# A second pair of banks, counts by ScalarE and sums by GpSimd in overlapped attention

**Profile.** One profiled execution on the slowest core, in us unless ns is written; L12 is line 12 of the kernel. 1 busy time (PEld: TensorE's weight loads), 2 busy tenths in 40 slices (PEclk: granted clock), 3 DMA queues, 4 the chain that ended last, 5 costly groups with the idle time before them and its releaser, 6 DMA issues.

```text
span 1761.6 us, 24200 instructions
## 1 busy us (share of the span) xinstructions
PE 1501.4 (85%) x8186; PEld 718.2 (41%) x8186; DVE 1259.8 (72%) x2202; ACT 752.6 (43%) x1316; POOL 459.7 (26%) x438
## 2 busy tenths in 40 slices
PE   2178687891999999389989999998899999999998
PEld 1044344450565556113323233223444544544544
DVE  6987768737789996599988887864665555555555
ACT  5263535223455554237667777773222222222221
POOL 4212111100576774521000000000223323223222
PEclk7589898996999999679999999999999999999999
DMA  5211212114465554575200202117000000000000
GB/s 172 74 44 45 78 39 81 48 37 129 140 188 181 177 183 138 140 122 111 49 13 12 49 0 47 32 26 143 1 1 0 24 0 0 24 0 0 24 12 13
DMA packets 115030, 114.29 MB, mean 65 GB/s; under 512 B 59448, under 2 KB 87352, under 8 KB 114944
## 3 DMA queue, kind: packets, MB, share of 16 engines
q1 hardware_dynamic: 108896, 94.10, 19.8%
q0 software_dynamic: 5760, 18.88, 3.9%
q10 hardware_dynamic: 288, 0.20, 0.0%
HBM read 59.53 MB, written 31.46 MB: 52 GB/s over the span
## 4 chain that ended last, share of the span: by engine, by line
PE 63%; DVE 21%; issue 5%; ACT 5%; POOL 3%; DMA 2%; SPq 0%; DVEq 0%; ACTq 0%; POOLq 0%
PE PS L1982 18%; PE PS L829 11%; PE PS L2005 9%; PE PS L1445 5%; PE PS L844 5%; PE PS L1434 4%; DVE WORK L1573 4%; PE PS L1425 4%; PE PS L1995 2%; ACT BIG L1343 1%; POOL WORK L1831 1%; DVE WORK L559 1%; PE PS L837 1%; DVE WORK L581 1%; PE PS L819 1%
## 5 line engine op out<-in xcount | busy, mean ns | idle before, releaser
L1982 PE MATMUL PS<-BIG 128*128 128x512 f16 x1536 | 342.5, 383 | 10.3 <-DVE BIG L2060 4.6
L1573 DVE TENSOR_REDUCE WORK<-PS 128x2 f32<-128x1024 f32 x256 | 304.3, 1217 | 47.5 <-PE PS L1425 46.9
L1343 ACT ACTIVATE BIG<-PS 128x512 f32<-128x512 f32 x512 | 278.8, 598 | 102.1 <-PE PS L1434 101.7
L1982 PEld LDWEIGHTS PS<-BIG 128*128 128x128 f16 x1536 | 151.5, 99 | 192.6 <-issue 11.8
L1425 PE MATMUL PS<-BIG 128*128 128x512 f16 x512 | 201.4, 401 | 25.1 <-DVE WORK L1573 17.1
L1434 PE MATMUL PS<-BIG 128*128 128x512 f16 x512 | 196.2, 386 | 7.6 <-ACT BIG L1343 3.0
L829 PE MATMUL PS<-BIG,WORK 128*128 (+1 forms) x1152 | 183.1, 316 | 15.2 <-DVE WORK L864 12.6
L2005 PE MATMUL PS<-BIG 128*128 128x512 f16 x768 | 173.8, 379 | 1.8 <-DVE BIG L2080 1.8
L1918 ACT ACTIVATE WORK<-PS 128x512 f32<-128x512 f32 x64 | 38.2, 597 | 308.3 <-PE PS L1982 308.3
L2060 DVE SCALAR_TENSOR_TENSOR BIG<-PS,WORK 128x512 f32<-128x512 f32 x64 | 44.1, 690 | 142.2 <-ACT WORK L1918 142.2
L829 PEld LDWEIGHTS PS<-BIG,WORK 128*128 128x128 f16 x1152 | 111.3, 99 | 78.5 <-issue 20.0
(11 more groups left out here) (244 smaller groups left out, 2211.3 us busy)
## 6 DMA issues: line engine op xcount, KB each, us to landing
wdq_scratch<-WORK SPq DMA_DIRECT2D x48, 256.0 KB, 2.3
WORK<-in_L_ffn_w_dram SPq DMA_DIRECT2D x32, 352.0 KB, 3.6
y_scratch<-WORK SPq DMA_DIRECT2D x40, 256.0 KB, 2.1
BIG<-BIG SPq DMA_DIRECT2D x96, 64.0 KB, 2.3
X<-in_x_dram SPq DMA_DIRECT2D x4, 1024.0 KB, 9.1
WORK<-in_L_ffn_w_dram SPq DMA_DIRECT2D x16, 256.0 KB, 3.0
WORK<-in_L_ffn_gate_w_dram SPq DMA_DIRECT2D x16, 256.0 KB, 3.5
WORK<-in_L_ffn_up_w_dram SPq DMA_DIRECT2D x16, 256.0 KB, 3.0
```

What stands on the lines that cost most here:

```text
L1343: nc.scalar.activation(PB[:, tp, 2 * h + j, :], BBANK[j], ACT.Exp, scale=SOFT_SCALE).then_inc(exp_ok, 1)
L1573: v.tensor_reduce(MXU[:, g % 2, c:c + 2], APAIR[h % 2], AX_X, ALU.max, negate=True).then_inc(max_ok, 1)
L1982: ins = nc.tensor.matmul(bank[b], fxT[:, p, a, k * P:(k + 1) * P], w[:, c, l, k, :], start=(i == 0), stop=(i == 3 * KD - 1))
```

**Timings so far.**

| What | us |
|---|---|
| median of three runs | 1758.28 |
| profiled execution, its own time | 1763.13 |
| its span in the trace | 1761.6 |
| TensorE / VectorE / ScalarE / GpSimd busy in the span | 1501.4 / 1259.8 / 752.6 / 459.7 |
| 31 to 96 (adjacency of batch 0): TensorE / VectorE / ScalarE busy | 12.38 / 57.47 / 24.79 |
| 96 to 173 (overlapped batch 1) | 63.44 / 60.10 / 38.82 |
| 173 to 260 (overlapped batch 2) | 67.17 / 64.86 / 39.33 |
| 260 to 347 (overlapped batch 3) | 66.84 / 71.16 / 34.77 |
| 347 to 397 (shared expert of the last batch) | 47.43 / 17.92 / 13.37 |

**Task.**

```python
x = x + tanh(g_xattn[0]) * adjacency(ctx_512, layernorm(x), Wq, Wk, gamma_raw)
x = x + tanh(g_ffn[0])   * moe(layernorm(x), gate_w, w1, w3, w2, sw1, sw3, sw2)
...                                   # then attention over ctx_512 and a quantized FFN

def adjacency(h, adj_raw, Wq, Wk, gamma_raw):
    sim = einsum('bhnd,bhmd->bnm', Q, K) / (sqrt(d) * H)
    k = max(1, int(n * 0.3))                              # 153 of 512
    threshold = top_k(sim, k)[0][:, :, -1:]
    A = sigmoid(sim) * (sim >= threshold)
    A = (A + swapaxes(A, -1, -2)) * 0.5
    return (1 - sigmoid(gamma_raw)) * adj_raw + sigmoid(gamma_raw) * A

shared = silu(x @ sw1) * (x @ sw3) @ sw2                  # 704 wide, two halves of 352
```

**Modification.**

- The gate and up matmuls of halves 1 and 3 of an overlapped batch write attention's banks 2 and 4. In halves 1 to 4 (in the last batch 1 to 7) TensorE transposes the product of the half before behind, and no longer ahead of, the gate and up matmuls.
- The trials' counts move to ScalarE: the sum of sign(threshold - similarity) over 512 elements, with the row's threshold as bias and an accumulator for the sum. Batch 0 leaves two of its four tiles with VectorE. ScalarE makes the counts of trial i behind the silu of half i and ahead of that half's sigmoids.
- GpSimd multiplies the sigmoids by the gate and adds the batch's own similarities to x; VectorE is left with one addition for each tile, that of the transposed ones.
- Where a batch begins, the rows of the next tile are normalised and transposed ahead of the last two down products, and the four similarity matmuls are laid between these; before, they stood ahead of them, on the batch before. The statistics of the similarities come behind the first tile's low half.

```diff
             def counts(b, n):
+                act.wait_ge(th_ok, b * TRIES + (n + 1))
+                rows = counted_rows(b)              # b == 0: tiles 2 and 3, else all four
+                for i, r in enumerate(rows):
+                    done = counted(b, n) + i
+                    if n or i >= 2:
+                        act.wait_ge(cnt_ok, done - 1)
+                    nc.scalar.activation(signs[b > 0][:, i % 2, :], sim[:, r, :], ACT.Sign, bias=th_try[:, r:r + 1],
+                                         scale=-1.0, accum_out=tally[n % 2][:, r:r + 1]).then_inc(cnt_ok, 1)
...
                 for i in range(2 * R):              # a_scalar, overlapped batch b
                     t, h, u = t0 + i // 2, i % 2, 2 * t0 + i
-                    if i > 0:
+                    if i > 0 and i not in BEHIND[b]:
                         act_thi(act, SH, NEAR, 1 - h, u - 1)
-                    act_sil(act, SH, NEAR, h, u, 0)
+                    act_sil(act, SH, NEAR, h, u, pair_of(b, i))
+                    if i in BEHIND[b]:
+                        act_thi(act, SH, NEAR, 1 - h, u - 1)
+                    if i < TRIES:
+                        counts(b, i)
                     if h == 0 and t + 1 < t0 + R:
                         act_hi(act, SH, NEAR, (t + 1) % 2, t + 1)
                     if i < 2:
                         sigmoids(b, (2 * i, 2 * i + 1))
...
+        BEHIND = [()] + [range(1, R + 1)] * (B - 1) + [range(1, 2 * R)]
+
+        def pair_of(b, i):
+
+            return i % 2 if b == B or i <= R else 0
...
                 if b > 1:                           # a_tensor, where batch b begins
                     turn_hidden(2 * t0 - 1)
+                turn_rows(t0)
+                if b > 1:
                     finish(2 * t0 - 2)
+                    if b < B:
+                        similarities(b, (0, 1))
                     finish(2 * t0 - 1)
-                turn_rows(t0)
+                    if b < B:
+                        similarities(b, (2, 3))
...
-                    if i > 0:
+                    if i > 0 and i not in BEHIND[b]:
                         turn_hidden(u - 1)
+                    if b < B and i == 1:
+                        pe.wait_ge(sim_sb, b * R + R)
                     pe.wait_ge(SH.tx_lo, t + 1)
-                    pe_hg(SH, near(t), t % 2, E - 2 + h, 0 if b < B else h)
+                    pe_hg(SH, near(t), t % 2, E - 2 + h, pair_of(b, i))
+                    if i in BEHIND[b]:
+                        turn_hidden(u - 1)
...
-            def search_step(n):
-                for r in range(R):
-                    link(v.tensor_scalar(topw, sim[:, r, :], th_try[:, r:r + 1], None, ALU.is_ge, ALU.add,
-                                         accum_out=count[:, r:r + 1]))
+            def search_step(b, n):
+                now, last = tally[n % 2], tally[1 - n % 2]
+                dve.wait_ge(th_ok, b * TRIES + (n + 1))
+                if b == 0:
+                    for r in range(R // 2):
+                        link(v.tensor_scalar(topw, sim[:, r, :], th_try[:, r:r + 1], None, ALU.is_ge, ALU.add,
+                                             accum_out=rank[:, r:r + 1]))
+                    link(v.tensor_scalar(now[:, 0:R // 2], rank[:, 0:R // 2], -2.0, float(S), ALU.mult, ALU.add))
+                dve.wait_ge(cnt_ok, counted(b, n) + len(counted_rows(b)))
...
+            def own_similarities(b):                # a_gpsimd
+                for r in range(R):
+                    xt = X[:, b * R + r, :]
+                    pool.wait_ge(xmix, b * R + (r + 1))
+                    pool.wait_ge(adj_ok, b * R + (r + 1))
+                    nc.gpsimd.tensor_tensor(xt, sim[:, r, :], xt, ALU.add).then_inc(own_ok, 1)
...
             def mix(b, rows):                       # a_vector, b > 0
-                    link(v.scalar_tensor_tensor(xt, sim[:, r, :], GATES[:, 6:7], xt, ALU.mult, ALU.add))
-                    v.scalar_tensor_tensor(xt, ABANKS[r % 2], GATES[:, 6:7], xt, ALU.mult, ALU.add).then_inc(x1_ok, 1)
+                        dve.wait_ge(own_ok, (2 * b - 1) * R + (r + 1))
+                        v.tensor_tensor(xt, ABANKS[r % 2], xt, ALU.add).then_inc(x1_ok, 1)
...
                 enter(t0)                           # a_vector, overlapped batch b
-                search_start(b)
-                dve_lo(dve, SH, NEAR, t0 % 2, t0)
-                search_step(0)
-                half(u, t0, 0)
-                search_step(1)
-                half(u + 1, t0, 0)
-                search_step(2)
-                half(u + 2, t0, 0)
+                dve_lo(dve, SH, NEAR, t0 % 2, t0)
+                norm(t0 + 1)
+                if t0:
+                    y_in(t0 - 1)
+                search_start(b)
+                half(u, t0, pair_of(b, 0))
+                search_step(b, 0)
+                half(u + 1, t0, pair_of(b, 1))
+                search_step(b, 1)
+                half(u + 2, t0, pair_of(b, 2))
+                search_step(b, 2)
                 window((0, 1))
```

More of the change, by code:

```diff
@@ L95, in build @@
         ctx_in = sem("ctx_in")
-        wqk_in = sem("wqk_in")
         gates_in = sem("gates_in")
@@ L116, in build @@
         topw = carve(WORK, "topw", 20480, [P, S])
+        signs = [carve(WORK, f"signs{i}", at, [P, 2, S], F16) for i, at in enumerate((16384, 20480))]
         sig = [carve(WORK, f"sig{r}", at, [P, S]) for r, at in enumerate((16384, 18432, 22528, 24576))]
@@ L137, in build, with counted_rows, counted @@
         TRIES = 3
+        tally = (count0, count1)
+        def counted_rows(b):
+            return range(R // 2, R) if b == 0 else range(R)
+        def counted(b, n):
+            return n * (R // 2) if b == 0 else TRIES * (R // 2) + ((b - 1) * TRIES + n) * R
         SIM_SCALE = 1.0 / (float(C // 4) ** 0.5 * 4)
@@ L147, in build @@
         sig_sb = sem("sig_sb")
+        th_ok = sem("th_ok")
+        cnt_ok = sem("cnt_ok")
+        own_ok = sem("own_ok")
         xmix = sem("xmix")
@@ L250, in fast_lo, with lo_chunk @@
                                                ALU.mult, ALU.subtract).then_inc(split_l, 1)
+        def lo_chunk(pool, n, slot, j):
+            pool.wait_ge(split_h, n * NCH + (j + 1))
+            nc.gpsimd.tensor_tensor(chunk_dst(j, slot, 1), chunk_stage(j), chunk_dst(j, slot, 0),
+                                    ALU.subtract).then_inc(split_l, 1)
         def split_lo(pool, n, slot):
             for j in range(NCH):
-                pool.wait_ge(split_h, n * NCH + (j + 1))
-                nc.gpsimd.tensor_tensor(chunk_dst(j, slot, 1), chunk_stage(j), chunk_dst(j, slot, 0),
-                                        ALU.subtract).then_inc(split_l, 1)
+                lo_chunk(pool, n, slot, j)
         def expert_src(e):
@@ L270, in a_sync @@
         def a_sync(sp):
-            sp.dma_start(wqk[:, 0, :], wq).then_inc(wqk_in, 16)
-            sp.dma_start(wqk[:, 1, :], wk).then_inc(wqk_in, 16)
+            sp.dma_start(wqk[:, 0, :], wq).then_inc(ctx_in, 16)
+            sp.dma_start(wqk[:, 1, :], wk).then_inc(ctx_in, 16)
             sp.dma_start(ctx_tok, ctx_rows).then_inc(ctx_in, 16)
@@ L301, in a_gpsimd, with gains @@
             link = Chain(pool, pool_chain)
+            def gains(b):
+                for r in range(R):
+                    pool.wait_ge(sig_sb, b * R + (r + 1))
+                    nc.gpsimd.tensor_scalar(sig[r], sig[r], GATES[:, 6:7], None, ALU.mult).then_inc(own_ok, 1)
+            def own_similarities(b):
+                for r in range(R):
+                    xt = X[:, b * R + r, :]
+                    pool.wait_ge(xmix, b * R + (r + 1))
+                    pool.wait_ge(adj_ok, b * R + (r + 1))
+                    nc.gpsimd.tensor_tensor(xt, sim[:, r, :], xt, ALU.add).then_inc(own_ok, 1)
             link(nc.gpsimd.memset(ident[:, :], 0.0))
@@ L307, in a_gpsimd @@
                 split_lo(pool, h, E - 2 + h)
-            for e in range(LATE):
-                split_lo(pool, 2 + e, e)
+            for t in range(TT - R):
+                for i, (n, e, j) in enumerate(early_chunks(t)):
+                    if (t % R, i) == (1, 0):
+                        gains(t // R + 1)
+                    if (t % R, i) == (2, 1):
+                        own_similarities(t // R + 1)
+                    lo_chunk(pool, n, e, j)
             pool.wait_ge(split_l, 7 * NCH)
@@ L329, in head, with similar @@
                     nc.scalar.activation(dst, ABANKS[i], ACT.Copy).then_inc(qk_sb, 1)
+            def similar(b):
                 for r in range(R):
@@ L337, in sigmoids, with counts @@
                     nc.scalar.activation(sig[r], sim[:, r, :], ACT.Sigmoid, scale=SIM_SCALE).then_inc(sig_sb, 1)
+            def counts(b, n):
+                act.wait_ge(th_ok, b * TRIES + (n + 1))
[6 more added lines that the diff above has]
+                                         scale=-1.0, accum_out=tally[n % 2][:, r:r + 1]).then_inc(cnt_ok, 1)
             def mixes(b, rows):
@@ L345, in a_scalar @@
```

(121 more changed lines are left out.)

**Predicted.** TensorE bounds each overlapped batch's tail, so relieving VectorE pays only in entry and search. Batches 1 to 3 +10 us, batch 0 about -4, last batch about -5: sum +1 to +2, forecast 1760 us, range 1735 to 1777.

**Outcome.** Change in run time: +0.52%.

The changed kernel takes 1768.63 us (median of 10 runs), the kernel before on the same chip 1758.43 us (10 runs): ratio 1.0052, 95% interval [1.0038, 1.0066], so it is slower by about 9 us.

A forecast was written before the change was run, and what follows sets the result against it.

The forecast's parts named there:

- three sides: Whole kernel against the one before: faster by over 0.2% (chance 0.36), within 0.2% (0.24), slower (0.40).
- search longer by 9 us in each batch: Overlapped batches, first gate and up matmuls to picked threshold: ScalarE's queued counts, about 10 us, lengthen it by about 9.
- entry shorter by 7 us in each batch: Overlapped batches' start: 5 us off by moved statistics and hidden similarities, 2 more by faster first matmuls; batch 1 about 3.
- The 2 us more for the first 24 matmuls: Part of the entry's 7 us: these matmuls, at 6.38 us, need no longer start at a lowered clock.
- batch 0 shorter by 4 us: Batch 0's trials: VectorE's counts are halved, about -4 us.
- last batch shorter by 5 us: Last batch: two hidden round trips of silu, product and transposes, about 1.6 us each, and the row transposes: about -5.
- GpSimd's additions save nothing: Tail of an overlapped batch, about 32 us bounded by TensorE: moving additions from VectorE to GpSimd saves nothing there.
- The other side: Overlapped batches: TensorE keeps the high clock, idle ScalarE absorbs counts; some 10 us less each, about 1722 (faster: chance 0.36).

**Why the prediction held in its main term and missed in the entry's.**

The forecast was 1760 us, from 1735 to 1777, nearly no change with slower as the likeliest of the three sides; 1768.63 us was measured, 0.5% slower, inside the range.

**The main cause.** Moving the trials into ScalarE's queue, each behind its half, makes each overlapped batch's search longer than the rest of the change saves. ScalarE already went silu, table load, sigmoids, split of weights, table load, silu; the change puts four counts of 0.71 us behind each of three silus, and VectorE moves the threshold only when they are done. From a batch's first gate and up matmuls to its first window of maxima it took 25.7, 27.3 and 25.7 us before and 32.9, 37.0 and 31.1 us after. With the counts given back to VectorE and each trial again ahead of its half, all else as changed, it took 25.0, 27.5 and 27.4 us and the kernel 1740.05 us (ratio 0.9890 [0.9863, 0.9916]). With ScalarE counting but trials ahead it was 1760.45 us, with VectorE counting behind the halves 1756.72 us: engine and place are each enough to lose 17 to 20 us of the 28. Of the 19 us gained when both are undone, 10 come from batch 0, where ScalarE keeps half of the counts.

**Term: search longer by 9 us in each batch.** Measured +7.2, +9.7, +5.4 us, 22.3 for 27. The mechanism is as forecast, the sizes are not. In batch 1 of the changed kernel VectorE's largest waits are for what ScalarE does only behind the counts of a trial.

```profile
DVE BIG L960 <- ACT BIG L947: 9.5, 2, 5.4
DVE BIG L951 <- ACT BIG L939: 4.8, 2, 2.6
DVE WORK L637 <- ACT WORK L384: 1.9, 1, 1.9
```

The prediction put a count at 0.85 us and the twelve at 10; they come every 0.71 us, 8.5 us together, as the read of the accumulator overlaps its neighbours. Nearly all of that shows: with every count made twice, 8.4 us more a batch, the way to the first window grew by 7.3 to 8.2 us. The prediction had the trial's place behind the half in one clause (the first count no longer runs under the first matmuls; the third trial's arithmetic stands ahead of the windows) and priced the arithmetic at 2 us. This was too little. From the third silu to the first window it takes 9.7, 9.7 and 8.6 us for 2.6, 2.1 and 2.6 before; in batch 2 the third trial's counts are 2.8 of it and the arithmetic 4.4 (211.07 to 215.46), about 2 of these by short operations of VectorE that last longer beside GpSimd. Alone, with VectorE counting, the place costs 17 us in the kernel's time, in part by such meetings too.

**Term: entry shorter by 7 us in each batch. This is the step that failed.** From the last gate and up matmuls of one batch to the first of the next, batch 2 went from 17.7 to 15.9 us and batch 3 from 18.1 to 14.7: 1.8 and 3.3 us, not 5; the entry to the last batch grew from 8.9 to 11.4 us. The similarities do lie between the down products now, but the first transposes have moved ahead of both and wait for the reciprocal root of the variance, a string of 128 x 4 operations on VectorE. In the timeline of the changed kernel (start, us, engine, line) some of them last longer beside GpSimd's split, 2.2, 2.6 and 1.0 us in the three entries, 0.1 at most before:

```profile
164.31 0.16 DVE L177 TENSOR_TENSOR NEWT<-NEWT 128x4 f32<-128x4 f32 x1
...
164.61 2.64 POOL L267 TENSOR_TENSOR BIG<-WORK,BIG 128x704 f16<-128x704 f32 x2 [5.64 <-ACT BIG L251]
164.70 1.46 DVE L176 TENSOR_TENSOR NEWT<-RSTD 128x4 f32<-128x4 f32 x1
...
166.19 1.08 DVE L177 TENSOR_TENSOR NEWT<-NEWT 128x4 f32<-128x4 f32 x1
```

The 2 us more for the first 24 matmuls were counted on top, though they lie inside the search that had been priced already. They did get faster, 6.38 to 3.60 us, but in batch 2 the lowered clock had moved ahead of them. TensorE stands idle for 2.2 us ahead of those first transposes, and in batch 2 the down product behind them ran at a granted clock of 0.56 and took 3.69 us; in batch 3 the same nine matmuls ran at 1.00 (the two lines are of the chain of waits after):

```profile
169.44 3.69 PE PS L931 x9
...
263.70 2.10 PE PS L931 x9
```

This makes the difference between the two entries. In the profiles of the changed kernel and of the six made from it, the entries of batches 2 and 3 took 14.2 to 14.7 us in the five cases where this product had the full clock and 15.8 to 16.3 us in the nine where it had not. That the stretched operations and the clock make up all that is missing is not shown by a run of its own.

**Term: batch 0 shorter by 4 us.** Its trials went from 23.5 to 10.7 us. The halved counts are 4.4 us of 12.8; 8.0 are short operations of VectorE that had lasted longer beside GpSimd's splits and no longer do, which the forecast did not have. ScalarE, busy with counts, starts these splits later (GpSimd's first at 45.8 instead of 32.7 us), out of the trials' way. VectorE's operations up to the next projections then meet them and give 4.2 us back. With the entry of batch 1, forecast at 3 us, the first overlapped matmuls came 10.0 us earlier for 7 forecast.

**Term: last batch shorter by 5 us.** The two round trips of silu, product and transposes are gone from the chain, and from its first gate and up matmuls on the last batch is 1.9 us shorter. The new order gives part back at the end, where the last down product but one waits 3.3 us for the last silu and what VectorE does behind it (398.45 to 401.75), for 0.9 us before. And the entry, which the forecast had shortened too, is the one that grew by 2.5.

**The sum.** The forecast's terms add up to +1 us, and the profiles show +6.5. The three searches came out 4.7 us under the forecast and batch 0 with the entry behind it 3.0 under; the entries of batches 2 and 3 came out 8.9 over and the last batch with its entry 5.6 over. These misses cancel in part, so that the total lay this near is in part luck.

**GpSimd's additions save nothing.** As forecast: with VectorE adding them again the kernel took 1765.91 us, ratio 1.0056 [1.0037, 1.0074], the same as with GpSimd.

**The other side,** TensorE's lead and ScalarE's idle time giving 1722 us, did not come. TensorE does run ahead: the third gate and up matmuls end 11.8 us after the first began, for 21 to 23 before, but the third silu comes no earlier. With a single pair of banks the way to the first window was 32.9, 36.5 and 31.1 us, as with two. Nor did the clock stay high: its granted mean in the overlapped batches fell from 0.87, 0.90 and 0.86 to 0.83, 0.83 and 0.82. What the forecast left out is that undoing the trials' move in the overlapped batches alone turns the change into a gain of 19 us.

**What to carry to other kernels.**

Look at the order in an engine's queue, not at its busy share: ScalarE was busy 39 of 87 us and still set when the next silu came, so work moved there lands on the path (7.3 to 8.2 of 8.4 us a batch). An operation that a search step waits for belongs ahead of the pipelined half whose matmuls can hide it; behind it, the last step stands bare (9.7 us from the third silu to the window, 2.1 before). Look also at what TensorE does ahead of a product: where it stands idle before it, the product can run at the lower clock (3.69 for 2.10 us). When a change bundles several edits, price each with the others in place: here a net loss of 9 us is a gain of 19 and a loss of 28.

**What the runs showed of the hardware.**

VectorE's 128 x 4 operations take 0.16 to 0.18 us alone and up to 1.5 us while GpSimd reads and writes SBUF. From the timeline of the kernel before, batch 0:

```profile
50.27 0.16 DVE L569 TENSOR_TENSOR WORK<-WORK 128x4 f32<-128x4 f32 x1
50.33 4.51 POOL L255 TENSOR_TENSOR BIG<-WORK,BIG 128x704 f16<-128x704 f32 x3 [4.89 <-ACT BIG L238]
50.46 1.41 DVE L570 TENSOR_TENSOR WORK<-WORK 128x4 f32<-128x4 f32 x1
...
51.91 1.47 DVE L571 TENSOR_SCALAR WORK<-WORK 128x4 f32<-128x4 f32 x1
...
53.41 1.46 DVE L572 TENSOR_TENSOR WORK<-WORK 128x4 f32<-128x4 f32 x1
```

Three neighbours take about one GpSimd operation's length each (4.51 / 3 = 1.50 us). The Trainium skill, "SBUF — State Buffer", section "Who interferes with whom", says that VectorE and GpSimd share a pair of SBUF ports as an exclusive lock, held for a whole instruction, which a VectorE operation with two SBUF inputs or in a two-port mode needs too. The trace agrees, with 1.41 to 1.47 us beside 0.16.

The signs needed no table load of their own: behind a silu, ScalarE goes straight to the counts, and the 1.28 us loads come only at the changes to sigmoid and back to silu, twice each in a batch as before. With each trial ahead of its half the counts stood behind sigmoids and copies, and took no load there either.

The accumulator's read on ScalarE must not be added to its activation: it has 0.19 us of its own in the rows, but it starts 0.09 us before its activation ends and the next activation 0.10 us behind that start, so that the counts follow each other every 0.71 us, the length of the activation alone.
